# Where the search product stands in a tile of the attention loop

**Profiler page.** How to read it: one execution, slowest core, us unless ns; L and a number is a source line. 1 busy time by engine, 2 the same in 40 slices (tenths; PEclk the granted TensorE clock), 3 DMA queues, 4 the chain that set the end, 5 groups by cost and what they waited for, 6 DMA issues and landing times.

```text
span 3736.6 us, 52788 instructions
## 1 busy us (share of the span) xinstructions
PE 3457.0 (93%) x15816; PEld 2642.2 (71%) x15816; DVE 3130.6 (84%) x5296; ACT 2768.3 (74%) x5121; POOL 2854.8 (76%) x2244
## 2 busy tenths in 40 slices
PE   6999999999999989999999999999999999999963
PEld 5777667777777777777777777777767777777742
DVE  7999689986899879997899968999689987999742
ACT  5888778887787867777777777788777786777720
POOL 2999768895788948888588876888578894888800
PEclk9999999999999999999999999999999999999976
DMA  4000110003122241223322232222422223122266
GB/s 128 6 12 8 54 57 21 21 18 102 54 71 71 68 126 56 62 64 92 105 71 71 70 99 82 66 62 70 131 64 71 71 68 103 50 62 69 82 225 227
DMA packets 263885, 281.30 MB, mean 75 GB/s; under 512 B 144048, under 2 KB 144560, under 8 KB 263600
## 3 DMA queue, kind: packets, MB, share of 16 engines
q1 hardware_dynamic: 263600, 277.92, 24.6%
HBM read 168.82 MB, written 100.66 MB: 72 GB/s over the span
## 4 chain that ended last, share of the span: by engine, by line
PE 68%; DVE 10%; issue 8%; POOL 7%; DMA 3%; ACT 2%; SPq 1%; POOLq 0%; DVEq 0%; ACTq 0%
PE sum_bank L1033 10%; PE max_bank L854 10%; PE score_bank L920 10%; PE sum_bank L1029 9%; PE score_bank L922 9%; POOL probs_low L448 7%; DVE total_bank L736 4%; PE score_bank L886 4%; DVE tile_max L684 3%; PE side_bank L977 3%; PE side_bank L886 2%; DMA resid<-in_x 1%; PE side_bank L874 1%; PE side_bank L933 1%; PE side_bank L935 1%
## 5 line engine op out<-in xcount | busy, mean ns | idle before, releaser
L448 POOL TENSOR_TENSOR probs_low<-probs,probs_high 128x512 fp32r<-128x512 f32 x2048 | 2613.2, 1303 | 346.0 <-PE sum_bank L1033 259.2
L546 ACT ACTIVATE probs<-score_bank 128x512 f32<-128x512 f32 x2048 | 1235.0, 603 | 462.6 <-PE score_bank L922 396.0
L684 DVE TENSOR_REDUCE tile_max<-max_bank 128x1 f32<-128x512 f32 x1920 | 1302.8, 683 | 213.8 <-PE max_bank L854 209.0
L736 DVE TENSOR_TENSOR total_bank<-total_bank,probs 128x512 f32<-128x512 f32 x1856 | 1280.2, 690 | 59.0 <-ACT probs L546 44.7
L549 ACT ACTIVATE probs_high<-score_bank 128x512 fp32r<-128x512 f32 x2048 | 1233.0, 602 | 0.0
L1033 PE MATMUL sum_bank<-probs_low,values 128*128 128x512 f32 x2048 | 852.3, 416 | 39.6 <-POOL probs_low L448 35.2
L920 PE MATMUL score_bank<-queries,keys_high 128*128 128x512 f32 x2048 | 830.3, 405 | 13.7 <-ACT probs_high L549 6.7
L1029 PE MATMUL sum_bank<-probs_high,values 128*128 128x512 f32 x2048 | 819.6, 400 | 1.8 <-ACT sums_t L521 1.8
L922 PE MATMUL score_bank<-queries_shift,keys_low 128*128 128x512 f32 x2048 | 811.7, 396 | 0.0
L854 PE MATMUL max_bank<-keys_high,search_q 128*128 128x512 f32 x1792 | 748.8, 418 | 58.3 <-DVE tile_max L684 56.3
L1033 PEld LDWEIGHTS sum_bank<-probs_low,values 128*128 128x128 f32 x2048 | 384.8, 188 | 250.8 <-POOL probs_low L448 186.4
(11 more groups left out here) (153 smaller groups left out, 3239.0 us busy)
## 6 DMA issues: line engine op xcount, KB each, us to landing
x_in<-in_x SPq DMA_DIRECT2D x64, 1024.0 KB, 5.5
resid<-in_x SPq DMA_DIRECT2D x56, 1024.0 KB, 5.5
out<-resid SPq DMA_DIRECT2D x56, 1024.0 KB, 5.1
lat_scratch<-parts SPq DMA_DIRECT2D x128, 128.0 KB, 2.6
side_split<-lat_scratch SPq DMA_DIRECT2D x120, 128.0 KB, 3.0
mix_scratch<-parts SPq DMA_DIRECT2D x120, 128.0 KB, 2.7
side_split<-mix_scratch SPq DMA_DIRECT2D x96, 128.0 KB, 3.0
search_q<-queries SPq DMA_DIRECT2D x64, 128.0 KB, 4.4
```

The lines of the kernel that those rows point to most:

```text
L448: nc.gpsimd.tensor_tensor(probs_low[:, t % NL, :], probs[:, t % NE, :], raw(probs_high[:, t % NE, :]), ALU.subtract).then_inc(probs_low_re ...
L546: nc.scalar.activation(probs[:, t % NE, :], score_bank[t % 2][:, :], ACT.Exp).then_inc(probs_ready, 1)
L684: nc.vector.reduce_max(out, searched[:, :], AX.X).then_inc(max_taken, 1)
L736: nc.vector.tensor_tensor(total[:, :] if t == KEYTILES - 1 else total_bank[:, :], total_bank[:, :], probs[:, t % NE, :], ALU.add).then_inc ...
```

**Old kernel.**

| what | value |
|---|---|
| median time | 3740.91 us |
| time of the profiled execution | 3738.35 us |
| its span | 3736.6 us |
| mean granted TensorE clock | 0.977 |
| TensorE busy | 3457.0 us (93%) |
| VectorE busy | 3130.6 us (84%) |
| GpSimd busy | 2854.8 us (76%) |
| ScalarE busy | 2768.3 us (74%) |
| chain that ended last, by engine | PE 68%, DVE 10%, issue 8%, POOL 7%, DMA 3%, ACT 2% |
| search product (L854), idle of PE ahead of it | 58.3 us, of that 56.3 us until DVE's maximum |
| low product (L1033), idle of PE ahead of it | 39.6 us, of that 35.2 us until POOL's low half |

**Reference program.**

```python
def conv1x1(x, w):
    gain = 1.0 / np.sqrt(w.shape[1])
    return jnp.einsum('bchw,oc->bohw', x, w * gain)

def casual_attention(q, k, v):
    score = jnp.einsum('bcn,bcm->bnm', q, k)
    score = jax.nn.softmax(score, axis=-1)
    return jnp.einsum('bnm,bcm->bnc', score, v)
...
th, ph, g = (conv1x1(feature_map, w).reshape(B, L, HW) for w in (w_theta, w_phi, w_g))
lat = casual_attention(th, ph, g).reshape(B, L, H, W)
sa_out = gamma_sa * conv1x1(lat, w_o) + feature_map
enc = conv1x1(sa_out, w_theta).reshape(B, L, HW)
lat2 = casual_attention(enc, phi_c, phi_c).reshape(B, L, H, W)
out = gamma_moca * conv1x1(lat2, w_o) + sa_out
```

**Change tried.** The search products of a tile all stand between the high and the low product. Before, the first of them stood at the front of the tile, ahead of the score products, and only a second one, where a tile has two (block 0 of a batch), stood between the high and the low product. The other engines' programs are the same.

```diff
@@ -1009,9 +1009,6 @@
                 for t in range(KEYTILES):
                     n = kb * KEYTILES + t
 
-                    beside = searches(j, t)
-                    for to, i in beside[:1]:
-                        search(b, to, i)
                     ahead = t + LEAD
                     if ahead < KEYTILES or not last:
                         if ahead == KEYTILES:
@@ -1027,7 +1024,7 @@
                         pe.wait_ge(sums_copied, kb + FIRST)
                     pe.wait_ge(probs_high_ready, n + 1)
                     mm(sum_bank[:, :], values[:, t, :], probs_high[:, t % NE, :], start=t == 0, stop=False)
-                    for to, i in beside[1:]:
+                    for to, i in searches(j, t):
                         search(b, to, i)
                     pe.wait_ge(probs_low_ready, n + 1)
                     mm(sum_bank[:, :], values[:, t, :], probs_low[:, t % NL, :],
```

**After the run.** Slower: a run takes 1.6% more time than it did.

The kernel with the search products between the high and the low product takes 3800.23 us, the median of 4 runs (3798.05 to 3803.6), beside 3741.24 us for the kernel before; the ratio is 1.0158 (95% interval 1.0146 to 1.017). It is 59 us slower; the forecast was 3764 us with a range up to 3784 us.

The account below looks back on a forecast made before the run. TensorE sets the pace most of the time, interrupted by GpSimd, ScalarE and VectorE pins. About 0.65 us for each of 49 blocks gives 32 us, batch 0 may win 2; with absorption 23 us: 3764 us, range 3740 to 3784.

Parts of the forecast that it names:

- loops which enter and leave by the same product keep their length: On TensorE: search-to-search or low-to-low loops keep their length; only paths entering by one product and leaving by another count.
- The start of the block, 0.23 us up to the low product: Block's start: the search now stands behind ScalarE's pin on the score product, 0.23 us up to the low product releasing GpSimd.
- Tile 26, 0.4 us: VectorE's chain from tile 23 moves 0.70 us later; TensorE waits for row_max, low product about 2019.0, 0.4 us later.
- about 0.65 us for a block: Loss for a block from tile 26 and the block's start; 49 blocks in batches 1 to 7 give 32 us.
- The pins may absorb part: Pins by GpSimd's low half, ScalarE's copy and VectorE's row maximum may absorb part of the loss, so 23 us taken.
- Batch 0, where I gave a win of 2 us: Batch 0 is bound by GpSimd and may win 2 us.
- The rival that VectorE absorbs the delay (3721 us): Score products fill TensorE's wait at tile 26, VectorE absorbs 0.70 us; 0.4 us back in 49 blocks; chance of faster 0.13.

**Why the prediction was wrong.**

The direction was right, the size was not: I forecast 3764 us (3740 to 3784), and the kernel takes 3800.23 us, 59 us more than before instead of 23.

The main cause of the outcome: VectorE takes its maxima and its additions in one fixed order. The search, 0.7 us later in its tile, delays the maximum at which VectorE had been idle, and with it every addition behind; ScalarE may run only four tiles ahead of the additions, so it stops, and TensorE's next score product stops behind ScalarE. At the start of a block a second delay comes on top: the first addition, started 0.70 us later, now runs behind GpSimd's subtraction and takes 1.49 us instead of 0.69 (blocks 1 to 6 of batches 2 to 7). With five buffers for the exponentials in place of four the changed kernel took 3750.59 us; with the five buffers but the wait for the addition left at four tiles it took 3803.59 us. So some 50 of the 59 us pass through that one wait. With the fifth buffer the kernel before took 3742.79 us, the same as without it (3742.52 us).

- That loops which enter and leave by the same product keep their length, and that only paths between different products count: it held. The kernel with four late searches (tiles 10, 23, 26 and 27) took 3812.76 us, the one with all of them late 3800.23 us: what counts is where, not how many. In the kernel with all of them late, the low products keep their distances to within 0.03 us from tile 3 to 8, from 9 to 16 and from 18 to 25.
- The start of the block, 0.23 us up to the low product: measured 0.23 us.
- Tile 26, 0.4 us: measured 0.28 us. The maximum of tile 25 came 0.69 us later against the low product of tile 25 (1.26 us behind its start, 0.57 before), as forecast. From that maximum to the low product of tile 26 it then took, by the timeline, 1.71 us, before 2.13 us: 0.42 us were given back, where I had reckoned 0.30. I had also put the low product of tile 26 at 2018.59 us from the chain of waits; by the timeline it starts at 2018.43.
- The step that failed is the sum "about 0.65 us for a block". It followed the late maximum to one exit, row_max at tile 26, and left out the other: the additions that stand between the maxima on VectorE, and the four buffers that tie ScalarE to them. Measured was 1.33 us for a block. The steps that the sum lacks are 0.48 us at tile 3 and 0.63 us at tiles 17 and 18. In batches 2 to 7 the 0.48 us rest on the longer first addition as well: without its 0.80 us, by an estimate from these two numbers, there would be no step at tile 3. The sum also took 49 blocks alike: block 6 of a batch measured 1.76 us, because it has no search at tile 26 and so nothing to give back there, and block 0 measured nothing (0.15 us less on average).
- "The pins may absorb part" was used to cut 30 us to 23. One pin did absorb: at tile 9 TensorE's low product waited for GpSimd in all 35 blocks 1 to 5 of batches 1 to 7 before, and in none after, and 0.23 us of the delay are given back there in each block. The sum over the blocks grew all the same.
- Batch 0, where I gave a win of 2 us, loses 3.5 us. In blocks 1 to 6 it goes up 0.23 us at tile 0 and 0.42 us at tile 3 and gives 0.23 us back at tile 9, 2.5 us in all. Another 1.6 us stand in block 7, but the kernel with the same order, five buffers and the wait for the addition at four tiles does not have them (0.0 us), so they are not shown to come from the order.
- The rival that VectorE absorbs the delay (3721 us) did not come about: TensorE's wait ahead of the search did fall, from 56.3 to 4.9 us, but the wait for row_max took its place, 94.8 us after 30.5.

The trace before held what was needed. ScalarE waited there 15.1 us in 8 waits for the first addition of a block; they stand in block 0 of seven batches and in block 7 of batch 0, not in the full blocks, but they show that the link exists. The slack of a link that shows no wait has to be worked out: the addition of tile 14 ended 0.11 us before ScalarE's exponential of tile 18 began (2000.14 + 0.69, and 2000.94), and in the changed kernel, where that exponential did wait for it, the gap is 0.12 us (2032.08 + 0.69, and 2032.89). So there was no slack left for the 0.70 us by which the addition was to be moved. This gap is 0.11 to 0.12 us in all 42 blocks 1 to 6 of batches 1 to 7 before.

The Trainium skill, Perfetto Trace Analysis, section Optimization Strategy, says that a gap which repeats for a stretch on the engine that ought to be saturated can mean too few buffers. This case agrees: TensorE waited for ScalarE ahead of a score product 116 times, 42.1 us in all, in the same places of block after block, and with one more buffer 18 times, 6.9 us.

**What to carry to other kernels.**

When an operation moves on one engine, list everything that stands behind its consumer in the consumer's own program, not only what reads its result; each of those is an exit by which the delay leaves, and each has its own slack in buffers. Look first at the place where the consumer is idle until the moved operation: from there to its next idle time the whole stretch is shifted, and what matters is the shortest slack in that stretch. Ask also which instructions of other engines a shifted one will then run beside, for its length can change. A deeper ring of buffers on the link is a cheap test of such a theory, and keeping one of its waits at the old depth tells which reader had been the tight one.

**What the runs showed of the hardware.**

VectorE's first addition of a block reads both operands from SBUF; the later ones read one from PSUM. In blocks 1 to 6 of batches 2 to 7 it took 0.69 us in the kernel before and 1.48 to 1.49 us in the changed kernel, though the work is the same. (In batches 0 and 1 it took 1.5 to 1.6 us before already.) What differs is GpSimd. Before:

```profile
1979.90 0.69 DVE L730 TENSOR_TENSOR total_bank<-probs 128x512 f32<-128x512 f32 x1
1980.13 2.85 POOL L448 TENSOR_TENSOR probs_low<-probs,probs_high 128x512 fp32r<-128x512 f32 x2 [0.25 <-ACT probs_high L549]
```

Here VectorE starts 0.23 us ahead of GpSimd, and GpSimd's two low halves take 2.85 us, where two take 2.54 us elsewhere (at 2004.30 us). In the changed kernel GpSimd is first:

```profile
2011.03 4.42 POOL L448 TENSOR_TENSOR probs_low<-probs,probs_high 128x512 fp32r<-128x512 f32 x3 [0.37 <-PE sum_bank L1030]
```

VectorE's addition starts at 2011.38, and it ends at 2012.87, about 0.55 us after GpSimd's first half (2011.03 + 1.29). Whoever comes second seems to stand still while the other reads. With only the searches of tiles 10, 23, 26 and 27 late, the first addition of one block took 3.83 us: GpSimd worked without a pause until 182.00 us, and the addition ended at 182.55, again 0.55 us behind it. The Trainium skill, SBUF — State Buffer, section Who interferes with whom, states that a VectorE instruction with two SBUF inputs contends with a GpSimd instruction that reads SBUF, and that the order of issue decides who is blocked. The traces agree, with 0.3 us on GpSimd in the one order and 0.8 us on VectorE in the other. So of the 1.5 us by which this addition ends later in the changed kernel, only 0.7 us are the late search, and the other 0.8 us this contention. No run here took the contention away by itself, so its share of the loss is an estimate: 0.80 us is more than the step of 0.48 us at tile 3, and that step would be gone without it. With the fifth buffer the addition still took 1.49 us, and the step was gone all the same, for ScalarE then had the room of one more tile.
